# A new order of the prologue: parts stored and stacked one by one, first scores head by head, gate rows and two modulations inside the first unit

## What was changed

The order of work is changed around the prologue; the arithmetic stays. SP stores a part as soon as it is made, each part has its own semaphore, and the stacks are copied part by part (of unit 0's key stacks ACT issues those of the first two parts, SP that of the third). ACT makes the second part of unit 0 ahead of the values. The first scores go head by head, with the values of unit 1 after head 3 and the transposed input of unit 2 after head 7. The gate rows, the modulations of layers 1 and 2 and the cut of the first MLP weight move into unit 0 (groups 0, 1, 2 and 0), the gated projection of unit 0 from group 2 to group 5. Loads move: the projection weights of layer 0 go ahead of the modulation weights of layers 1 and 2; the rotation weights come behind the stacks of unit 0; the short weights and the MLP weights of layer 0 come behind the stacks of unit 1. One row buffer of the rotation (WTr) lies in G and no longer in the modulation weights. The stacks of unit 2 are issued ahead of the weight loads of layer 2.

```diff
-    CUT_AT = {(0, 2): 2, (0, 4): 3, ...
+    CUT_AT = {(0, 0): 1, (0, 2): 2, (0, 4): 3, ...
+    GATED_FIRST = 5
+    MODULATED_AT = {1: 1, 2: 2}
...
     d_order = [("ada", 0), ("rep", 0)]
-    for u in range(2):
-        d_order += [("t1", u)] + qk_jobs(u) + v_jobs(u)
-    d_order += [("ada", 1), ("rep", 1), ("ada", 2), ("rep", 2)]
-    d_order += [("s", 0, h) for h in range(H)] + [("nm", 0), ("t1", 2), ("gate",)] + qk_jobs(2)
+    V_AFTER, T1_AFTER = 3, 7
+    d_order += [("t1", 0)] + qk_jobs(0) + v_jobs(0) + [("t1", 1)] + qk_jobs(1)
+    for h in range(H):
+        d_order += [("s", 0, h)] + {V_AFTER: v_jobs(1), T1_AFTER: [("t1", 2)]}.get(h, [])
+    d_order += [("nm", 0)] + qk_jobs(2)
...
-        WTr = Wadar[:, :, :].rearrange("p l n -> p (l n)")[:, 0:NSK]
+        WTr = Gl[0:CR + 1, VQ:VQ + NSK]
...
             # SP
+            load_projection(0)
             load_modulation(1)
             load_modulation(2)
-            load_short(1)
-            load_projection(0)
-            load_mlp(0)
-            sp.dma_start(Wl, ...)
-            sp.dma_start(Pn, ...); sp.dma_start(Pnr, ...)
...
             def store_parts(u):
-                sp.wait_ge(p1_done, 2 * u + 2)
-                sp.wait_ge(p2_done, 2 * u + 2)
-                sp.wait_ge(p3_done, 2 * u + 2)
...
-                for p in range(3):
+                for p, made in enumerate((p1_done, p2_done, p3_done)):
+                    sp.wait_ge(made, 2 * u + 2)
                     sp.dma_start(scr[i, p]..., parts[...]).then_inc(parts_out[i][p], 16)
...
             store_parts(0)
             stack_parts(0)
+            sp.dma_start(Wl, ...); sp.dma_start(WTr[CR:CR + 1, :], ...)
+            sp.dma_start(Pn, ...); sp.dma_start(Pnr, ...)
             store_parts(1)
-            stack_parts(1)
+            stack_part(1, 0)
+            stack_part(1, 1)
             load_maxima(0)
+            stack_part(1, 2)
+            load_short(1)
+            load_short(2)
+            load_mlp(0)
             used(sp, ("gate",))
...
-            load_short(2)
+            store_parts(2)
             load_short(3)
-            store_parts(2)
+            stack_parts(2)
             load_qkv(2)
             load_projection(2)
-            stack_parts(2)
...
             # POOL
-                    if u < NU and g == GATED_AT[0]:
+                    if u < NU and g == (GATED_AT[0] if u else GATED_FIRST):
                         gated_projection(u)
...
             # ACT
-            for u in range(2):
-                modulate(u)
-                if u == 1:
-                    act.wait_ge(parts_out[0], 16 * 3)
-                    act.wait_ge(ks_set, 2)
-                    stack(act, 0, 1)
-                qk_of(u)
-                v_of(u)
-                second_casts(u)
-            used(act, ("rep", NL - 1))
-            act.wait_ge(consts, CONSTS)
-            scores_out(0, range(H))
+            modulate(0)
+            qk_of(0)
+            second_casts(0)
+            v_of(0)
+            modulate(1)
+            act.wait_ge(ks_set, 2)
+            for p in range(2):
+                part_stored(act, 0, p)
+                stack(act, 0, 1, p)
+            qk_of(1)
+            second_casts(1)
+            for h in range(H):
+                scores_out(0, (h,))
+                if h == V_AFTER:
+                    v_of(1)
+                if h == T1_AFTER:
+                    modulate(2)
             maxima(0)
-            modulate(2)
             qk_of(2)
...
             # DVE
-            norm_1(1)
             cut_weights(0)
             cut_input(0)
+            norm_1(1)
             normalise(ln_no(1, 1), 1)
             second_parts(0)
             key_rows(1)
             cut_input(1)
-            second_parts(1)
-            link(nc.vector.memset(h2S[:, :], 1.0))
-            nc.vector.memset(G[FR:FR + 1, :, FC, :], 1.0).then_inc(consts, 1)
-            key_rows(2)
-            for L in (1, 2):
-                modulation_rows(L)
-                modulation(L)
             norm_1(2)
             normalise(ln_no(1, 2), 2 % B)
-            cut_weights(1)
+            second_parts(1)
             for h in range(0, H, 2):
                 maxima(0, h)
...
+                    if u == g == 0:
+                        gate_rows()
...
+                    if u == 0 and g in MODULATED_AT:
+                        modulation_rows(MODULATED_AT[g])
+                        modulation(MODULATED_AT[g])
...
             # PE
+            def one_head(u, h):
+                i, rows = u % NQ, slice(ODD * (h % 2), ODD * (h % 2) + KS_ROWS)
+                if h == 0:
+                    pe.wait_ge(stk_in[i], 16 * STACKS * (u // NQ + 1))
+                name = ("s", u, h)
+                d = d_take(name)
+                for k in range(NT):
+                    last = mm(d[:, k * T:(k + 1) * T], QS[i][rows, h // 2, k * P:(k + 1) * P],
+                              KS[i][rows, h // 2, :], start=True, stop=True)
+                d_give(last, name)
...
             modulation(0)
-            for u in range(2):
-                input_transposed(u)
-                qk_of(u)
-                v_of(u)
-            for L in (1, 2):
-                modulation(L)
-            for h in range(0, H, 2):
-                scores(0, h)
+            input_transposed(0)
+            qk_of(0)
+            v_of(0)
+            input_transposed(1)
+            qk_of(1)
+            for h in range(H):
+                one_head(0, h)
+                if h == V_AFTER:
+                    v_of(1)
+                if h == T1_AFTER:
+                    input_transposed(2)
             maxima(0)
-            input_transposed(2)
-            gate_rows()
             qk_of(2)
```

More of the change, by code:

```diff
@@ L52, in cond_sequence_kernel @@
     CUTS = [(0, None), (0, 0), (1, None), (1, 0), (1, 1), (1, 2), (1, 3), (2, None), (2, 0)]
-    CUT_AT = {(0, 2): 2, (0, 4): 3, (1, 2): 4, (1, 5): 5, (2, 2): 6, (2, 5): 7, (3, 2): 8}
+    CUT_AT = {(0, 0): 1, (0, 2): 2, (0, 4): 3, (1, 2): 4, (1, 5): 5, (2, 2): 6, (2, 5): 7, (3, 2): 8}
     KS_ROWS = SLOTS * HD
@@ L181, in cond_sequence_kernel @@
                 d_order += v_jobs(u + 2)
+            if u == g == 0:
+                d_order += [("gate",)]
             if u >= 1 and mlp_input_at(u) == (g, 1) == (0, 1):
@@ L194, in cond_sequence_kernel @@
                 d_order += spread_jobs(u + 2)
+            if u == 0 and g in MODULATED_AT:
+                d_order += [("ada", MODULATED_AT[g]), ("rep", MODULATED_AT[g])]
             if u >= 1 and mlp_input_at(u) == (g, 1) == (1, 1):
@@ L348, in cond_sequence_kernel @@
         WT = W2[1][:, :, :, :].rearrange("p e c n -> p (e c n)")[:, 0:NSK]
-        WTr = Wadar[:, :, :].rearrange("p l n -> p (l n)")[:, 0:NSK]
-        vs = G[:, :, :, :].rearrange("p e c t -> p (e c t)")[:, 0:VQ]
+        Gl = G[:, :, :, :].rearrange("p e c t -> p (e c t)")
+        vs = Gl[:, 0:VQ]
+        WTr = Gl[0:CR + 1, VQ:VQ + NSK]
         Up = sb("Up", [DR, B, DR])
@@ L442, in cond_sequence_kernel @@
         sq_done = sem("sq_done")
-        parts_out = [sem(f"parts_out{i}") for i in range(2)]
+        parts_out = [[sem(f"parts_out{i}_{p}") for p in range(3)] for i in range(2)]
         stk_in = [sem(f"stk_in{i}") for i in range(NQ)]
@@ L534, in norm_job, with part_stored, stack @@
             return ("t1" if kind == 1 else "t3", u)
-        def stack(eng, u, s):
+        def part_stored(eng, u, p):
+            eng.wait_ge(parts_out[u % 2][p], 16 * (u // 2 + 1))
+        def stack(eng, u, s, p):
             dst = (QS, KS)[s][u % NQ]
             src = scr[u % 2, :, s * C:(s + 1) * C, :].rearrange("p (h e r) t -> e p r h t", e=2, r=HD)
-            for e in range(2):
-                for slot in range(SLOTS):
-                    part = ((0, 0, 0, 1, 1, 2), (0, 1, 2, 0, 1, 0))[s][slot]
+            for slot, part in enumerate(((0, 0, 0, 1, 1, 2), (0, 1, 2, 0, 1, 0))[s]):
+                for e in range(2):
                     at = ODD * e + HD * slot
-                    eng.dma_start(dst[at:at + HD, :, :], src[e, part]).then_inc(stk_in[u % NQ], 16)
+                    if part == p:
+                        eng.dma_start(dst[at:at + HD, :, :], src[e, part]).then_inc(stk_in[u % NQ], 16)
         block = ctx.enter_context(nc.Block())
@@ L605, in _, with stack_part, stack_parts @@
                 load_x(b)
+            load_projection(0)
             load_modulation(1)
             load_modulation(2)
-            load_short(1)
-            load_projection(0)
-            load_mlp(0)
-            sp.dma_start(Wl, t["rot_w"].rearrange("(p t) c -> p t c", t=16)).then_inc(l3_in, 16)
-            sp.dma_start(Pn[:, :], t["rot_p"][0:P, :]).then_inc(pt_in, 16)
-            sp.dma_start(Pnr[:, :], t["rot_p"][P:C, :]).then_inc(pt_in, 16)
             def store_parts(u):
                 L, i = u // B, u % 2
-                sp.wait_ge(p1_done, 2 * u + 2)
-                sp.wait_ge(p2_done, 2 * u + 2)
-                sp.wait_ge(p3_done, 2 * u + 2)
```

(97 more changed lines are left out.)

## The computation

```python
ada = silu(c) @ W_ada + b_ada                # 4 x 864: shift, scale, gate, twice
h = layernorm(x) * (1 + scale_msa) + shift_msa
q, k, v = split(h @ W_qkv + b_qkv)           # 16 heads of 9
attn = softmax(q @ k.T * 9 ** -0.5)
x = x + gate_msa * ((attn @ v) @ W_proj + b_proj)
h = layernorm(x) * (1 + scale_mlp) + shift_mlp
x = x + gate_mlp * (gelu(h @ W1 + b1) @ W2 + b2)   # layer 1: 4 experts, the best 2 mixed
...
# at the end: x rotated with R = expm(A(c)), A skew-symmetric from silu(c) @ W.T + b,
# in a basis taken from P by a QR of 64 reflection steps
```

## Where the time went without the edit

| what | value |
|---|---|
| median of 3 runs | 656.6 us (656.21 to 658.63) |
| profiled execution, its own time / its span | 661.1 us / 659.4 us |
| mean granted clock of TensorE | 0.858 |
| busy in the span: PE, DVE, ACT, POOL | 503.1, 451.2, 314.5, 276.8 us |
| share of the chain that ended last: DVE, PE, POOL, issue | 31%, 31%, 16%, 12% |
| granted clock from 34 to 50 us and from 50 to 70 us | 0.50, 0.51 |

### Profiler output for the unedited kernel

One profiled execution on the slowest core, in us unless ns is written; L12 is line 12 of the kernel. 1 busy time (PEld: TensorE's weight loads), 2 busy tenths in 40 slices (PEclk: granted clock), 3 DMA queues, 4 the chain that ended last, 5 costly groups with the idle time before them and its releaser, 6 DMA issues.

```text
span 659.4 us, 12080 instructions
## 1 busy us (share of the span) xinstructions
PE 503.1 (76%) x3990; PEld 330.9 (50%) x3990; DVE 451.2 (68%) x1410; ACT 314.5 (48%) x451; POOL 276.8 (42%) x659
## 2 busy tenths in 40 slices
PE   2535677867867868699878957996997688888887
PEld 0301324545444545466646645673675455655554
DVE  7465588888878877776576684667678667557452
ACT  1212523723634526437738743782586284253521
POOL 6310156666656666644443362345245434110200
PEclk9755867978868888888979977895899699699998
DMA  7530621720201202002000020002001101100000
GB/s 194 163 86 2 195 68 24 227 57 12 82 14 29 56 1 58 27 1 82 0 2 1 1 70 13 1 2 82 1 2 45 38 1 29 56 1 1 2 10 27
DMA packets 47519, 29.11 MB, mean 44 GB/s; under 512 B 6036, under 2 KB 45534, under 8 KB 47332
## 3 DMA queue, kind: packets, MB, share of 16 engines
q1 hardware_dynamic: 46486, 27.90, 15.0%
q10 hardware_dynamic: 972, 0.44, 0.2%
HBM read 22.28 MB, written 5.94 MB: 43 GB/s over the span
## 4 chain that ended last, share of the span: by engine, by line
DVE 31%; PE 31%; POOL 16%; issue 12%; SPq 4%; DMA 3%; ACT 2%; ACTq 1%; POOLq 0%; DVEq 0%
PE A L1989 7%; PE D L2012 5%; DVE Pt L1306 3%; DVE vb L1443 3%; DVE nm L1241 3%; DVE xh L1175 3%; PE O L1815 3%; POOL qsc L822 3%; DVE sc L1251 2%; POOL qsc L827 2%; PE D L1775 2%; POOL rstd L774 2%; PE D L1659 2%; POOL qsc L828 2%; POOL qsc L826 2%
## 5 line engine op out<-in xcount | busy, mean ns | idle before, releaser
L1030 ACT ACTIVATE PT<-A 128x1024 f32<-128x1024 f32 x96 | 98.1, 1022 | 68.8 <-PE A L1801 68.1
L954 ACT CAST sc<-D 128x512 bf16<-128x512 f32 x96 | 56.0, 583 | 95.5 <-PE D L1775 95.4
L1659 PE MATMUL D<-ident 128*128 128x128 f32 x512 | 83.8, 321 | 19.4 <-DVE nm L1241 19.1
L1659 PEld LDWEIGHTS D<-ident 128*128 128x128 f32 x512 | 74.1, 226 | 32.7 <-DVE nm L1241 23.3
L820 POOL TENSOR_SCALAR qsc<-vb 64x1 f32<-64x1 f32 x64 | 19.3, 301 | 160.0 <-DVE vb L1443 160.0
L1989 PE MATMUL A<-h2T,W 128*128 128x256 f32 (+1 forms) x240 | 81.4, 432 | 1.5 <-ACT G L984 1.4
L1241 DVE TENSOR_REDUCE nm<-D 128x2 bf16<-128x512 f32 x96 | 66.3, 691 | 19.3 <-PE D L1775 18.4
L1775 PE MATMUL D<-KS,QS 54*128 54x256 bf16 x384 | 42.3, 301 | 45.3 <-DVE nm L1241 38.3
L1815 PE MATMUL O<-PT,V 128*32 128x256 f32 x768 | 62.7, 448 | 1.0 <-ACT PT L1030 0.5
L1306 DVE SCALAR_TENSOR_TENSOR Pt<-vb,qsc,Pt 64x143 f32<-64x143 f32 (+31 forms) x64 | 32.9, 514 | 27.2 <-POOL qsc L829 27.0
L774 POOL TENSOR_TENSOR rstd<-ve,mhalf 128x2 f32<-128x2 f32 x24 | 16.9, 706 | 79.1 <-DVE ve L1167 79.1
(11 more groups left out here) (279 smaller groups left out, 1023.7 us busy)
## 6 DMA issues: line engine op xcount, KB each, us to landing
parts_scratch<-parts SPq DMA_DIRECT2D x36, 144.0 KB
QS<-parts_scratch SPq DMA_DIRECT2D x144, 36.0 KB
KS<-parts_scratch SPq DMA_DIRECT2D x132, 36.0 KB
W<-in_L_cond_w_dram SPq DMA_DIRECT2D x10, 288.0 KB
gates<-gates_scratch SPq DMA_DIRECT2D x3, 576.0 KB, 5.4
W<-in_L_cond_W_dram SPq DMA_DIRECT2D x1, 1134.0 KB
WF<-in_L_cond_w_dram SPq DMA_DIRECT2D x5, 216.0 KB
x<-in_x_dram SPq DMA_DIRECT2D x4, 144.0 KB, 3.9
```

The costliest lines, as they stand in the source:

```text
L954: release(nc.scalar.copy(sc[:, h // 2, :, :], D(name)[:, :].rearrange("p (n k) -> p n k", n=NT)), name)
L1030: release(nc.scalar.activation(PT[:, n % NPT, :, :], A(name)[:, :, :], ACT.Exp, scale=SCALE), name)
L1659: mm(into, ident[:, :], ident[:, :], start=True, stop=True)
```

## Expected

The prediction took the prologue, a chain of single steps not bound by any engine's total, as the limit: unit 0 starts 16.5 us earlier, gives back 4 to 5 us, so about 12 us remain, giving 644.5 us (637 to 652 us).

## Timing with the edit

The edit saved 2.3% of the run time.

| | before | after |
|---|---|---|
| median of 4 runs each | 657.62 us (656.21 to 660.75) | 641.74 us (640.93 to 643.12) |
| profiled execution, its own time / its span | 661.1 / 659.4 us | 642.18 / 640.4 us |
| mean granted clock of TensorE | 0.858 | 0.883 |

The ratio is 0.9765, with a 95% interval of 0.9731 to 0.9799: 15.9 us less by the medians. The forecast was 644.5 us.

The account below looks back on a forecast made before the run.

Parts of the forecast that it names:

- The scores start about 15 us earlier.: Prologue: earlier stacks, with two modulations and a weight cut out of the way, let the scores start about 15 us earlier.
- I keep 14 to 15 us: Prologue, from the scores' start to the maxima's transpose: 13.1 us before, expected to take 14 to 15 us head by head.
- Unit 0 starts near 51.5 us, 16.5 us earlier: End of the prologue: the first score matmul for unit 0's weights, at 68.26 us before, comes near 51.5 us.
- net give-back 4 to 5 us: Inside unit 0, ahead of the first reflection step: moved work less the mostly vanished short-weights wait costs 4 to 5 us.
- the forecast's 12 us: End of the kernel: it moves about 12 us earlier, unit 0's earlier start less the net give-back.
- the step from the maxima to unit 0: End of the prologue: loses the gate rows and a transpose, and goes from 8.6 us to about 5 us.
- near 31 us: Prologue: second casts ahead of values, stores part by part and no 1.1 MB weight load complete the stacks near 31 us.
- the forecast's terms: Unit 0: two modulations at about 2.5 to 3 us each, gate rows at 2.5 us and a 2.7 us cut come back.
- the wait for the short weights: Unit 0: the wait, of which the chain holds 7.23 us, mostly goes, as the load is queued ahead of the gates.
- From unit 1 on nothing changes: Units 1 onward: nothing changes, so the kernel's end moves by what unit 0 leaves, about 12 us.
- The way to the other side: Unit 0: second unit's stacks or the cut's weights come so late that it stalls beyond its gain; 662 us; slower, chance 0.04.

## Looking back

### Why the prediction was nearly right, and which of its steps failed

The main cause of the 15.9 us is the removal of waits ahead of the first reflection step of the rotation, worth 12.5 us at the maxima of unit 1 (109.61 us before, 97.07 us after): the parts of unit 0 are stored from 16.45 us on and not from 23.32 us, and the short weights that unit 0 cuts are loaded from 48.17 us on and not from 71.62 us on. A second cause, worth 2.3 to 2.6 us, lies in unit 7 and was not seen. The forecast of 644.5 us put 12 us on the first, but reached that figure by two errors that cancelled, and it put nothing on the second.

**Where the 12.5 us come from.** Two levers were tested by undoing them. With the order of the first 20 us put back, the maxima of unit 1 came 5.0 us later and the kernel took 644.8 us. With the change, VectorE cuts its first weights right away and is not slowed by fills on GpSimd, which the change moves too (the value tile of unit 0 to the start of GpSimd's program, the projection tile to VectorE), the second casts go ahead of the values, and each part is stored as soon as it is made. ACT's first cast for unit 1 comes at 23.29 us, and at 29.27 us with that order put back (31.31 us before). With the load of the short weights put back behind the gates, in a kernel with the moved work in the prologue, VectorE waited 5.12 us for it, and that kernel took 646.7 us and not 638.9 us. The kernel before had a wait of 3.02 us for the same load (2.29 us in a second trace); after the change there is none. What is left of the 12.5 us, some 2 to 4.5 us, was not tested by itself. It can lie in the norm of unit 2 ahead of the second remainders, in the values and the transposed input inside the score loop, or in the copies of key stacks, of which ACT issues ten for unit 0 and no longer twelve.

**"The scores start about 15 us earlier."** They did: the first maximum reduction moved from 45.70 to 28.39 us, 17.3 us. The forecast named earlier stacks, and two modulations and a weight cut that go out of the way. With these two and the cut put back, the first reduction came at 35.50 us, so 7.1 of the 17.3 us are theirs; with the order of the first 20 us put back it came at 34.07 us, 5.7 us later. But only the shift of the first 20 us lasts: with the moved work back in the prologue the kernel took 638.9 us and not 641.7 us, so moving it is worth nothing at the end.

**"I keep 14 to 15 us" for the first scores.** 14.8 us from the first score matmul (27.75 us) to the maxima's transpose (42.58 us). That one head at a time would help overlap was wrong to lean on: with pairs of heads that transpose came at 42.98 us and the kernel took 640.2 us.

**"Unit 0 starts near 51.5 us, 16.5 us earlier", and "net give-back 4 to 5 us".** Both terms were too small, by nearly the same amount (5.2 and about 4.3 us), and it is luck that their difference came out near the forecast's 12 us: 13.0 us at the first reflection step. Unit 0 started 21.7 us earlier (68.26 and 46.55 us), since the step from the maxima to unit 0 took 4.0 us and not 5 us, and the stacks were complete by 27.75 us and not near 31 us. Unit 0 gave 8.8 us back by its first reflection step: 24.8 us from the first exponential (47.15 to 71.92 us) against 16.0 us before. The moved work itself was priced nearly right: it cost about 11.8 us there (the same stretch is 13.0 us long with the moved work put back in the prologue), and the forecast's terms (two modulations at 2.5 to 3 us, the gates' 2.5 us, the cut's 2.7 us) make 10.2 to 11.2 us. What was mis-sized is the wait for the short weights, taken off against it. The 7.23 us that the chain holds are that load's time from issue to landing, and the forecast's net needs some 6 us from it; VectorE stood idle for it for only 3.02 us, and no more could go.

**"From unit 1 on nothing changes"** is the step that failed. In unit 7 of the kernel before, TensorE waits 3.43 us (2.97 us in a second trace) for the row of maxima. Its DMA stands in SyncE's queue behind the copies of stacks and nine rows of the skew matrix. Storing and copying part by part empties that queue 4.7 us sooner. With this alone, from unit 3 on, the kernel took 654.05 us against 656.34 us, and the wait was gone. The diff showed that the store function serves all units; the sum looked only at the prologue.

**The rest.** 12.5 and 2.3 to 2.6 us make about 15 of 15.9 us. The traced executions differ by 19.0 us, more than the medians, as the trace of before had a long stretch of low clock in unit 7 (62.6 us between two maxima, 59.2 us in the second trace). The remainder of 1 us is inside what the same kernel shows against itself (658.13 and 656.66 us). Differences of 2 to 3 us between the versions of the changed kernel need the same care: behind the maxima of unit 8, where all versions do the same work, three traces took 196.9 us (the moved work, the first 20 us or the pairs put back) and the other five 200.2 to 200.7 us. From 540 to 560 us the granted clock was 1.00 with the moved work put back and 0.74 in the changed kernel; what decides between the two is open.

**The way to the other side**, stacks or weights late enough to stall unit 0, didn't come about; the load of the short weights, at 48.17 us, was 18 us ahead of its use. It is real all the same: a load issued 9.5 us later (63.42 us, and 53.90 us with the moved work in the prologue) moved the maxima of unit 1 by 5.6 us, in a kernel that took 7.8 us more.

### What to carry to other kernels

Moving work out of a prologue into a unit whose next milestone waits for the same in-order engines only moves the bill; ask where the first chain that paces the steady state begins (here the first reflection step), and count only what arrives there. Look in the diff for functions that the steady loop shares with the prologue, and read each in-order DMA queue for what stands ahead of the one transfer that an engine waits for. A shift at the very front, by contrast, came through for the most part: 5.7 us at the first scores were 5.0 us at the maxima of unit 1 and 3.1 to 3.8 us in the time. And the wait that a late load costs is the idle time of the engine that needs it (here 3.02 us), not the load's own time on the chain (7.23 us).

### What the runs showed of the hardware

**Two heads for the price of one.** Four score matmuls of a pair, on rows 0 to 53 and 64 to 117, span 0.61 us (in the kernel before at 46.54 us, and again with the pairs put back). The two matmuls of a single head span as much. In the kernel after:

```profile
29.14 0.60 PE L1821 MATMUL D<-KS,QS 54*128 54x256 bf16 x2 [0.37 <-DVE nm L1270]
```

With the moved work put back, at a granted clock of 0.50 as in the kernel before:

```profile
36.26 0.61 PE L1815 MATMUL D<-KS,QS 54*128 54x256 bf16 x2 [2.98 <-DVE nm L1267]
```

At a granted clock of 1.00 the four of a pair span 0.40 us, in the kernel after:

```profile
395.12 0.40 PE L1808 MATMUL D<-KS,QS 54*128 54x256 bf16 x4
```

The Trainium skill, page "TensorEngine Tiling (Array Packing)", section "Tiling Modes", says that different tiles can run matmuls in parallel, with 64 rows each in two-fold row tiling; the trace agrees.

**Fills on GpSimd slow VectorE.** The timeline of before, 8 to 10 us:

```profile
8.22 0.96 POOL L736 MEMSET V<- 128x1024 f32 x1
8.31 1.04 DVE L1175 TENSOR_SCALAR xh<-x,mv,rstd 128x144 f32<-128x144 f32 x2 [0.15 <-POOL rstd L774]
...
9.33 0.83 POOL L849 MEMSET Wp<- 128x864 f32 x1
9.39 0.87 DVE L1178 COPY xh<-xh 128x160 f32<-128x160 f32 x1
```

After, with no fill beside them, the same two steps:

```profile
8.40 0.62 DVE L1204 TENSOR_SCALAR xh<-x,mv,rstd 128x144 f32<-128x144 f32 x2 [0.28 <-POOL rstd L793]
...
9.05 0.24 DVE L1207 COPY xh<-xh 128x160 f32<-128x160 f32 x1
```

0.42 and 0.63 us go, on the chain that ends in the stores. Both steps ended just behind the fill beside them (9.35 and 9.18 us; 10.26 and 10.16 us). With the fills put back beside them, in the run with the order of the first 20 us put back, the two steps take 1.04 and 0.87 us again. The Trainium skill, page "SBUF — State Buffer", section "SBUF: two separate sides", says that VectorE in a two-port mode and GpSimd share a port pair, which one of them holds for its whole instruction while the other waits. The trace agrees in that the steps ended only behind the fills, and a fill, which reads nothing, was enough; that the two steps ran in such a mode, no row shows.

**The clock in unit 0.** The stretches of the kernel after, with busy times of PE, PEld, DVE, ACT and POOL, granted clock, DMA share and GB/s:

```profile
50.00:54.00 4.00, 1.33 (x12) 0.56 (x10) 3.30 (x9) 1.02 (x1) 1.05 (x2) 0.97 0.79 197
54.00:58.00 4.00, 1.92 (x20) 0.58 (x20) 3.15 (x4) 0.59 (x1) 0.00 (x0) 0.50 0.41 112
```

TensorE was busy for only 1.33 of 4 us, behind VectorE's cut of weights, and then stood at 0.50, the lower of its two levels (1.2 and 2.4 GHz), for the stretches up to 70 us. The moved matmuls themselves are not slower for it: eight of a modulation take 0.71 us at 56.69 us, and took 0.71 us at 37.44 us in the prologue of the kernel before, also at 0.50. Whether the low clock made the rest of unit 0 longer, and so has a part in the 1.1 us that moving the work cost, was not tested.
